# Cross-attention: a mask pass of 128 rows instead of 2, and one matmul of zeros in each of the steps 3 to 15

### Which function is being tuned?

```python
x = _layernorm(x + rwkv_attention(x))          # 4 heads, recurrent over 64 tokens
x = _layernorm(x + cross_attention(x, ctx, mask))
x = _layernorm(x + moe_ffn(x))                 # 16 experts, 32 tokens of each sequence per expert

def cross_attention(q_input, kv_input, key_padding_mask):   # 16 heads of 8
    q, k, v = q_input @ W_Q + b_Q, kv_input @ W_K + b_K, kv_input @ W_V + b_V
    sim = einsum('bhqd,bhkd->bhqk', q, k) / sqrt(8)
    sim = where(mask[:, None, None, :], neg_inf, sim)
    attn = softmax(sim, axis=-1)
    return einsum('bhqk,bhkd->bhqd', attn, v) @ W_O + b_O
```

### What does the change do?

The mask tile gets 128 rows; VectorE first fills it with zeros and then writes rows 0 and 1 as before. `parsel` gets 128 rows, of which rows 2 to 127 are zero, so the pass contracts over 128 rows with the same sum. In steps 3 to 15 one matmul of zeros (128 rows, 512 columns, bf16) is issued after the scores and ahead of the transposes, into bank 6 or, in steps 10 to 12, bank 7.

```diff
-            mask_row = sa("mask_row", [2, NPAIR, S], BF16)
+            mask_row = sa("mask_row", [P, NPAIR, S], BF16)
...
-                pe.matmul(ps[:, i % 2, :], const("parsel"), mask_row[:, q, None, :].broadcast_to([2, 8, S]),
+                pe.matmul(ps[:, i % 2, :], const("parsel"), mask_row[:, q, None, :].broadcast_to([P, 8, S]),
...
                 if i == 13:
                     project_outputs(0)
+                if 3 <= i < 10 or 13 <= i < 16:
+                    stay_warm(1, 6)
+                elif 10 <= i < 13:
+                    stay_warm(1, 7)
                 if 2 <= i < N2 + 2:
                     if i >= 16:
                         stay_warm(2, 6)
...
             link(dve.memset(attT[:], 0.0))
+            link(dve.memset(mask_row[:], 0.0))
             dve.wait_ge(ld_c, 32)
-            link(dve.tensor_scalar(mask_row[:], key_mask[:], MASKED, None, ALU.mult))
+            link(dve.tensor_scalar(mask_row[0:2], key_mask[:], MASKED, None, ALU.mult))
...
-    put("cb", "parsel", (np.arange(2)[:, None] == part[None, :] // S).astype(bf))
+    put("cb", "parsel", (part[:, None] == part[None, :] // S).astype(bf))
```

### Where does the old version spend its time?

One profiled execution on the slowest core, in us unless ns is written; L12 is line 12 of the kernel. 1 busy time (PEld: TensorE's weight loads), 2 busy tenths in 40 slices (PEclk: granted clock), 3 DMA queues, 4 the chain that ended last, 5 costly groups with the idle time before them and its releaser, 6 DMA issues.

```text
span 261.2 us, 3989 instructions
## 1 busy us (share of the span) xinstructions
PE 235.3 (90%) x1427; PEld 162.2 (62%) x1435; DVE 192.1 (74%) x390; ACT 131.6 (50%) x244; POOL 122.3 (47%) x112
## 2 busy tenths in 40 slices
PE   6899977997668998999999898899999999999990
PEld 2344765974424665886885334488877777777770
DVE  2489489989997799534866998475898887766554
ACT  2502944401234444422344388777886577666422
POOL 3159264699953976650103153024576445522003
PEclk9999999999997999555999999999999999999997
DMA  6930000000000000000000021003123123000002
GB/s 245 387 132 0 3 0 1 4 4 0 3 0 0 0 0 3 0 0 1 3 0 3 0 75 46 0 4 120 13 107 123 17 103 123 0 1 3 1 0 80
DMA packets 4311, 10.48 MB, mean 40 GB/s; under 512 B 322, under 2 KB 2628, under 8 KB 4292
## 3 DMA queue, kind: packets, MB, share of 16 engines
q1 hardware_dynamic: 4004, 9.44, 10.8%
q10 hardware_dynamic: 288, 0.79, 0.8%
HBM read 9.70 MB, written 0.52 MB: 39 GB/s over the span
## 4 chain that ended last, share of the span: by engine, by line
PE 65%; DVE 21%; issue 6%; ACT 4%; DMA 2%; POOL 1%; POOLq 0%; DVEq 0%; SPq 0%
PE ps L560 9%; PE ps L562 8%; PE ps L561 8%; PE ps L437 5%; PE ps L591 3%; PE ps L255 3%; PE ps L611 3%; PE ps L427 3%; PE ps L336 2%; DMA xT<-in_xT 2%; PE ps L413 2%; PE ps L358 2%; PE ps L418 2%; PE ps L231 2%; DVE pick L1251 2%
## 5 line engine op out<-in xcount | busy, mean ns | idle before, releaser
L734 POOL TENSOR_TENSOR wl<-ew,wh 128x768 fp32r<-128x768 f32 x16 | 30.0, 1880 | 41.7 <-ACT wh L914 41.7
L1304 DVE TENSOR_TENSOR hid<-sg,ps 128x512 f32<-128x512 f32 x32 | 21.8, 686 | 18.5 <-ACT sg L946 10.2
L231 PE MATMUL ps<-zeros 128*128 128x512 bf16 x95 | 26.9, 404 | 2.9 <-DVE zeros L984 1.2
L1307 DVE TENSOR_TENSOR hid_l<-hid,hid_h 128x512 fp32r<-128x512 f32 x32 | 27.2, 872 | 0.9
L560 PE MATMUL ps<-xh,wh 128*128 128x512 f32 x64 | 25.2, 394 | 0.3 <-ACT xl L920 0.3
L725 POOL TENSOR_TENSOR khead_h<-kbonus,wb 128x512 fp32r<-128x512 f32 x16 | 17.8, 1113 | 15.5 <-PE ps L418 15.4
L562 PE MATMUL ps<-xh,wl 128*128 128x512 f32 x64 | 25.0, 390 | 0.0
L561 PE MATMUL ps<-xl,wh 128*128 128x512 f32 x64 | 24.9, 389 | 0.0
L951 ACT ACTIVATE hid_h<-hid 128x512 fp32r<-128x512 f32 x32 | 20.1, 631 | 4.9 <-DVE hid L1304 4.9
L946 ACT ACTIVATE sg<-ps 128x512 f32<-128x512 f32 x32 | 18.9, 595 | 6.3 <-PE ps L562 6.2
L893 ACT ACTIVATE probT<-ps 128x512 f32<-128x512 f32 x16 | 9.5, 595 | 21.7 <-PE ps L427 21.6
(11 more groups left out here) (192 smaller groups left out, 559.3 us busy)
## 6 DMA issues: line engine op xcount, KB each, us to landing
ew<-in_ew SPq DMA_DIRECT2D x8, 768.0 KB, 4.3
wb<-in_wb SPq DMA_DIRECT2D x1, 858.5 KB, 7.9
wa<-in_wa ACTq DMA_DIRECT2D x1, 581.5 KB, 5.8
xT<-in_xT SPq DMA_DIRECT2D x2, 256.0 KB, 4.4
ctxT<-in_ctxT SPq DMA_DIRECT2D x1, 512.0 KB, 6.2
x_tm<-in_x SPq DMA_DIRECT2D x1, 512.0 KB, 8.5
out<-x SPq DMA_DIRECT2D x4, 128.0 KB, 1.9
w<-in_w ACTq DMA_DIRECT2D x1, 193.5 KB, 3.9
```

Source lines behind the costliest of these rows:

```text
L231: pe.matmul(ps[:, b, :], zeros[:, 0:P], zeros[:], start=True, stop=True)
L734: pool.tensor_tensor(wl[:, e % 3], ew[:, e % WRING], wh[:, e % 3].bitcast(F32), ALU.subtract).then_inc(s["wl_done"], 1)
L1304: dve.tensor_tensor(hid[:, f, :], sg[:, f, :], ps[:, 2 * f + 1, :], ALU.mult).then_inc(s["hid_done"], 1)
L1307: dve.tensor_tensor(hid_l[:, e % 2, f, :], hid[:, f, :], hid_h[:, e % 2, f, :].bitcast(F32), ALU.subtract).then_inc(s["hl_done"], 1)
```

### How long did it take before?

| | |
|---|---|
| time, median of 3 runs | 265.79 us |
| span of the profiled execution | 261.2 us |
| TensorE busy | 235.3 us (90%) |
| VectorE busy | 192.1 us (74%) |
| ScalarE busy | 131.6 us (50%) |
| GpSimd busy | 122.3 us (47%) |
| share of the last chain: TensorE, VectorE | 65%, 21% |

### What was expected?

TensorE, at half clock, was taken to bound the cross-attention from about 104.5 to 125.3 us. Gains of 9 us less 2 for added matmuls and 1 for layer-norm work made 6 us, so 260.0 us, range 257.3 to 266.3 us.

### Did it help?

The changed kernel takes 254.22 us (median of 4 runs, 252.97 to 255.81) against 265.51 us for the kernel before (4 runs, 263.01 to 266.62): a ratio of 0.96, 95% interval 0.9529 to 0.967. The forecast was 260.0 us with a range of 257.3 to 266.3 us, so the direction was right and the gain, 11.3 us, is about twice the 5.8 us that were forecast.

The account below looks back on a forecast made before the run.

Parts of the forecast that it names:

- The clock will hold, about 9 us: Cross-attention's half-clock stretch: about four and a half steps stay at full clock, each giving back 2.07 us, about 9 us.
- also fills part of that wait: The full matmul added to each step partly fills TensorE's 1.30 us idle wait for VectorE, just ahead of the clock's fall.
- The added matmuls cost 2 us on the path, and the wider mask pass streams the same 512 columns: Steps: 13 matmuls of 0.215 us, 2.8 us together, about 2 us on the path; wider mask pass streams the same columns.
- VectorE's layer-norm work near step 13 comes to the front, 1 us: Near step 13, with TensorE fast again, VectorE's layer-norm work comes to the front, costing an estimated 1 us.
- The clear of the mask tile costs nothing: The mask tile's memset lies ahead of a 2.93 us wait of VectorE and costs nothing.
- 9 - 2 - 1 = 6 us: Whole kernel: about 9 us from the clock, less 2 for added matmuls and 1 for layer-norm work, giving 260 us.
- the strongest way to a slower time: Clock falls anyway at VectorE's wait, added matmuls paid mostly at half clock, 0.43 us each: about 269 us; slower 0.11.

### Why the direction was right and the size wrong

**The main cause: TensorE's clock, at half from about 104.5 to 125.3 us in the trace of the kernel before, stayed at full there in that of the changed one, and steps 9 to 15 took 16.14 us instead of 25.64. The mask pass on all 128 rows is enough for nearly all of it.** Alone, without the added matmuls, it brought the kernel to 255.43 us, close to the 254.22 us of the whole change, against 265.51 us before. What it does is shown by a forced wait: VectorE repeats one reduction ten times, so that TensorE idles for 8.1 to 8.9 us in the middle of the stage and its clock falls in every traced run. After this wait the kernel with the 2-row pass worked at half clock for about 25 us and took 273.55 us; with the wide pass and no added matmuls it was at full clock again 3 us after work resumed and took 261.21 us. With the wait and a second 2-row pass in each step, which streams as many columns as the whole change, the kernel took 286.50 us, and the clock was at half for some 50 us in its trace. TensorE is busy without a gap in all these stretches, so the busy time of the profile does not tell which clock a step will get.

Two limits belong to this. A 2-row pass does not always keep the clock down: in steps 0 to 2 of the kernel before, which do not yet multiply with the values, the clock was back after some 3 us of work. And these runs do not separate whether the chip is moved by the rows in use or by the short stops, about 0.24 us a step, that a change of width brings with it.

The Trainium skill, "TensorE: Matmul & The Clock Gate", section "What's actually happening", says that the clock is set by how busy the engine has lately been. In this case the busy time of the profile does not tell the clock: the kernel before was busy for 2.00 of the 2.00 us from 108 to 110 us and was granted 0.50.

**"The clock will hold, about 9 us": right.** From the mask pass of step 9 to that of step 15 the traces show 25.64 us before and 16.14 us after, 9.5 us less, the added matmuls in it included. That the clock holds was argued from more work in each step, which "also fills part of that wait", without saying which half of the change does it. TensorE idled for 1.24 us there instead of 1.30: the added matmul alone shortened the wait to 0.94 us, but the wide pass, which shortens the steps, alone lengthened it to 1.67. By the runs the wide pass alone is enough (254.25 to 256.17 us in 4 runs), and a matmul added beside a 2-row mask pass is enough in most runs: on 128 rows or on 2, it gave 254.69 to 260.43 us in six of eight runs and 270.60 and 280.57 us in the other two, where the kernel before took under 262 us once in 18.

**"The added matmuls cost 2 us on the path, and the wider mask pass streams the same 512 columns": the first step that failed.** The prediction counted three or four of the 13 added matmuls ahead of the 1.30 us wait; by the order of the program there are six, those of steps 3 to 8. That is not what failed. The matmul of zeros was priced rightly, 0.215 us, but the narrow pass was taken to cost what its columns cost. At full clock a step took 2.50 us before, 2.27 us with the wide pass alone, 2.67 us with the added matmul alone, and 2.48 us with both. The wide pass gives back 0.23 us a step and the matmul of zeros then takes 0.21, so the term is zero instead of 2 us. It could have been read beforehand: from start to start the pass of the scores, the mask pass and the transposes took 0.33, 0.31 and 0.50 us, while two full-width passes of the same 512 columns stood 0.23 us apart a line earlier. The Trainium skill, "TensorEngine Tiling (Array Packing)", section "Key Properties", says that a change of tiling mode drains the engine. The traces would agree in kind, with about 0.24 us a step for one change of width there and one back, and with two 2-row passes side by side starting 0.23 us apart; that a 2-row pass runs in another tiling mode no run here shows.

**"VectorE's layer-norm work near step 13 comes to the front, 1 us": the second step that failed.** TensorE was busy for 4.00 of 4.00 us in each of the windows from 112 to 124 us of the changed kernel. VectorE was busy for 3.8 of 4 us in the last two of them and kept up all the same; the term is zero.

**"The clear of the mask tile costs nothing": right.** It took 0.27 us ahead of a wait of 5.09 us.

Put together, 9.5 us instead of 9 - 2 - 1 = 6 us come from steps 9 to 15. The two traced runs differ by 8.1 us, since the changed one gained 1.9 us in steps 0 to 9, chiefly because a short fall of the clock lay elsewhere, and lost about 3 us before them. The other 3 us of the 11.3 lie between the traced runs and the medians: the traced run of the kernel before took about 263.0 us, 2.5 below its median, and that of the changed one 254.86, 0.6 above. The estimate of 9 us was thus read from the shortest of the four runs of the kernel before. Its longer runs beside the experiments have a lower mean granted clock (0.943 at 263.95 us, 0.939 at 265.51, 0.878 at 279.35), but where in the program they lost it no trace shows.

The case named as the strongest way to a slower time, the clock falling at VectorE's wait all the same, did occur in the trace of the wide pass alone; it cost about 7 us at half clock instead of some 21, because the clock came back.

What stays open is what the added matmuls bring beside the wide pass. With them the clock held behind the 1.24 us wait in the one trace taken, and with the wide pass alone it fell for about 7 us; but the times, 252.97 to 255.81 us with and 254.25 to 256.17 us without, overlap. Open too is why a matmul added to a 2-row pass keeps the clock up in most runs, while on 2 rows it did not bring it back after the forced wait. In the traces without a forced wait the clock held ahead of step 9 behind 0.85, 0.94 and 1.24 us of idle time (all with an added matmul) and fell behind 1.30 and 1.67 us (both without), so the shorter wait may be the reason; no run changes this wait alone.

### What carries over to other kernels?

A stretch where TensorE is busy all the time but granted half clock is not bound by its work alone: look for passes in it that use few rows, and try widening them with zeros before adding filler, since the widened pass cost nothing here and even made a step 0.23 us shorter. Read the price of a pass from the start of its neighbours, not from its own duration (0.39 us at full clock at either width here). Where the clock may or may not fall, one trace of each kernel proves little; a wait that forces the fall in every run shows cleanly which kernel recovers.

### What did the runs show of the hardware that was not expected?

- A pass of 512 columns on 2 rows between passes on 128 rows lengthens a step by 0.23 us (2.50 against 2.27 us), as much as one more full-width pass of 512 columns (0.215 us).
- TensorE can stay at half clock through work without a gap: about 25 us with one 2-row pass in each step, some 50 us in the trace with two, and 3 us with none, all after a forced wait. In steps 0 to 2, with a 2-row pass in each, the clock was back after some 3 us.
- The kernel before was once as fast as the changed one: of its 18 runs one took 254.77 us and the others 262.79 to 279.35, against 252.97 to 255.81 us in the 4 runs of the changed one. What the change bought is above all that the clock stays up.
